# Products nobody reads in TensorE's silences around the norms and the attention, and two small products moved

**Profile.** How to read it: one execution, slowest core, us unless ns; L and a number is a source line. 1 busy time by engine, 2 the same in 40 slices (tenths; PEclk the granted TensorE clock), 3 DMA queues, 4 the chain that set the end, 5 groups by cost and what they waited for, 6 DMA issues and landing times. The chain is left out here.

```text
span 2587.4 us, 116220 instructions
## 1 busy us (share of the span) xinstructions
PE 2495.7 (96%) x46044; PEld 2393.6 (93%) x46044; DVE 1801.5 (70%) x5718; ACT 1228.4 (47%) x2642; POOL 348.4 (13%) x523
## 2 busy tenths in 40 slices
PE   1899999999999999999899999999999999998999
PEld 1299999999999999999899999999999999997883
DVE  7966666666666666677666666666666666777996
ACT  0766663222233333377666642222333333676887
POOL 1520000000000000066100000000000000644545
PEclk9999999999999999999999999999999999998999
DMA  7810001222450000087700012222700000440006
GB/s 272 216 50 0 0 0 43 60 60 61 94 48 0 0 5 0 0 260 163 199 1 0 0 29 61 61 61 75 80 0 0 0 0 0 114 114 2 4 4 260
DMA packets 324014, 155.11 MB, mean 60 GB/s; under 512 B 155473, under 2 KB 319826, under 8 KB 319826
## 3 DMA queue, kind: packets, MB, share of 16 engines
q1 hardware_dynamic: 321600, 153.41, 23.0%
q10 hardware_dynamic: 2322, 0.53, 0.1%
HBM read 70.00 MB, written 50.33 MB: 47 GB/s over the span
## 5 line engine op out<-in xcount | busy, mean ns | idle before, releaser
L947 PE MATMUL banks<-x_row,w_taps 128*64 128x124 f32 (+2 forms) x40640 | 2200.5, 270 | 5.9 <-DVE x_row L1198 3.9
L947 PEld LDWEIGHTS banks<-x_row,w_taps 128*64 128x64 f32 x40640 | 2198.6, 135 | 7.9 <-issue 5.0
L1207 DVE SCALAR_TENSOR_TENSOR x_row<-banks,sweep_nbias,biased_row 128x128 f32<-128x128 f32 x2032 | 713.0, 351 | 716.6 <-PE banks L947 691.9
L696 ACT ACTIVATE biased_row<-state,sweep_bias 128x256 f32 (+1 forms) x762 | 512.7, 673 | 1041.2 <-DVE state L1210 606.9
L692 ACT ACTIVATE biased_row<-state,aff,gn_a 128x64 f32 (+1 forms) x1016 | 364.5, 429 | 183.9 <-DVE state L1216 181.0
L1210 DVE SCALAR_TENSOR_TENSOR state<-banks,sweep_nbias,biased_row 128x128 f32 (+1 forms) x1016 | 443.3, 436 | 0.0
L580 POOL TENSOR_TENSOR state<-state,stripe_a 128x256 f32<-128x256 f32 x96 | 66.9, 737 | 1982.6 <-DVE state L1210 1968.6
L1216 DVE SCALAR_TENSOR_TENSOR state<-banks,sweep_nbias,biased_row 128x64 f32 (+1 forms) x1016 | 236.8, 274 | 0.1
L1216 DVE SCALAR_TENSOR_TENSOR turn_ring<-banks,sweep_nbias,biased_row 128x64 f32<-128x64 f32 x1016 | 236.7, 274 | 0.0
L999 PEld LDWEIGHTS banks<-stripe_b,state 64*64 64x64 f32 x2048 | 81.8, 245 | 14.1 <-issue 14.1
L999 PE MATMUL banks<-stripe_b,state 64*64 64x112 f32 x2048 | 93.3, 320 | 0.0
(11 more groups left out here) (149 smaller groups left out, 927.2 us busy)
## 6 DMA issues: line engine op xcount, KB each, us to landing
state<-turn_ring SPq DMA_DIRECT2D x512, 64.0 KB, 1.9
resid<-state SPq DMA_DIRECT2D x94, 256.0 KB, 3.9
state<-x_in SPq DMA_DIRECT2D x16, 1024.0 KB, 20.6
stripe_a<-resid SPq DMA_DIRECT2D x32, 512.0 KB, 5.3
stripe_b<-resid SPq DMA_DIRECT2D x32, 512.0 KB, 5.4
out_y<-state SPq DMA_DIRECT2D x16, 1024.0 KB, 4.1
res<-resid SPq DMA_DIRECT2D x32, 256.0 KB, 7.3
resid<-state SPq DMA_DIRECT2D x16, 512.0 KB, 6.5
```

Of the source, the lines that this page charges most:

```text
L696: nc.scalar.activation(as_cells(n, biased_row[:, k, :, :]), cells(n, slice(0, B), i, k, g), ACT.Identity, bias=sweep_bias[:, n:n + 1]).the ...
L947: last = nc.tensor.matmul(out_ps[blk, :, lo:hi], w_taps[:, n % 2, s, blk], x_row[c][src][:, :, s + lo:s + hi], start=at == 0, stop=at == T ...
L1207: nc.vector.scalar_tensor_tensor(x_row[c][par][:, :, 2:2 + HALF], ps, nb, br, ALU.max, ALU.add).then_inc(row_ready[c], 1)
```

**Old kernel.**

| what | value |
|---|---|
| median of 3 runs | 2589.78 us (2588.08 to 2590.45) |
| the profiled execution's own time | 2589.27 us |
| its span | 2587.4 us |
| TensorE (PE) busy | 2495.7 us, 96% |
| VectorE (DVE) busy | 1801.5 us, 70% |
| ScalarE (ACT) busy | 1228.4 us, 47% |
| GpSimd (POOL) busy | 348.4 us, 13% |
| mean granted TensorE clock | 0.991 |
| convolution products (L947) | 2200.5 us in 40640 instructions |
| key and value products (L999) | 93.3 us in 2048 instructions |
| unread products (L853) | 96 instructions (two for each product) |

**Reference program.**

```python
x = x + L0(_gn(x))   # group norm, 64x64 product, relu, 64x64 product, residual
x = x + L1(_gn(x))   # 4 sweeps: down, up, right, left
x = x + L2(_gn(x))   # 4 sweeps again, other weights, no bias
x = x + L3(_gn(x))   # attention without softmax, then a gelu feed-forward

def step(prev, row):                      # one row of a sweep, 127 rows in turn
    new = row + relu(conv1d_9taps(prev, w, b))
    return (new, new)

# L3
k = layernorm(k, kln_w, kln_b); v = layernorm(v, vln_w, vln_b)    # per head, 8 wide
kv = einsum('bhnd,bhne->bhde', k, v) / N
av = einsum('bhnd,bhde->bhne', q, kv)
h1 = gelu((av + x) @ o1_w.T + o1_b); out = h1 @ o2_w.T + o2_b + x
```

**Patch.** It adds unread products behind the first feed-forward (18), behind each layer of sweeps (23) and at several points of the attention, raises those behind the statistics of a layer from 4 to 8 and those ahead of the last feed-forward from 1 to 4. `keep_warm` takes the bank to write into as an argument. The products of `uv` with `wq` and with `o1_t` go ahead of the key and value tiles, in place of one unread product there; the third, with `q_col`, stays ahead of tile 2. On VectorE the copies of those products (`mixing_weights`) go from ahead of the first group sum to behind the second. The gram tail first waits for tile 61 to have been copied, as its unread products write into that tile's bank.

```diff
-    WARM_ENDS = 1
-    WARM_STATS, WARM_BLOCK, WARM_SWEEP, WARM_TURN = 4, 5, 4, 16
+    WARM_FFN, WARM_LAYER = 18, 23
+    WARM_FOLD, WARM_MASK, WARM_MIX, WARM_ENDS = 6, 5, 3, 4
+    WARM_GRAM = {1: 6, 2: 1, 3: 1}
+    WARM_STATS, WARM_BLOCK, WARM_SWEEP, WARM_TURN = 4, 5, 8, 16
...
-            def keep_warm(products):
+            def keep_warm(products, spare=bank[5]):
                 for _ in range(products):
-                    nc.tensor.matmul(bank[5][:, 0:P], gmats[:, 0, :], ones[:].bitcast(F32), start=True, stop=True)
+                    nc.tensor.matmul(spare[:, 0:P], gmats[:, 0, :], ones[:].bitcast(F32), start=True, stop=True)
...
             for n in range(NS):
                 if n % 4 == 0:
+                    keep_warm(WARM_LAYER if n else WARM_FFN, bank[1])
                     stat_products(n > 0)
                     keep_warm(WARM_SWEEP)
                 sweep(n)
                 if n % 4 == 1:
                     keep_warm(WARM_TURN)
+            keep_warm(WARM_LAYER, bank[1])
             stat_products(True)
...
             nc.tensor.matmul(bank[4][:, 0:B * KVN], ones[0:C, :].bitcast(F32), kvb_all[0:C].rearrange("p b n -> p (b n)"), start=True, stop=False)
+            keep_warm(WARM_FOLD)
             pe.wait_ge(weights_folded, 1)
...
-            keep_warm(WARM_ENDS)
+            nc.tensor.matmul(bank[6][:, 0:C], uv[:, 0, :], wq[:], start=True, stop=True)
+            nc.tensor.matmul(bank[6][:, C:2 * C], uv[:, 1, :], o1_t[0:C, :], start=True, stop=True)
...
                 if n == KV_BANKS - 1:
                     operands()
-                    nc.tensor.matmul(bank[6][:, 0:C], uv[:, 0, :], wq[:], start=True, stop=True)
-                    nc.tensor.matmul(bank[6][:, C:2 * C], uv[:, 1, :], o1_t[0:C, :], start=True, stop=True)
...
+            pe.wait_ge(kv_copied, KV_TILES - 2)
             for n in range(KV_TILES - GRAM_LAG, KV_TILES):
+                keep_warm(WARM_GRAM.get(n - KV_TILES + GRAM_LAG, 2), bank[3])
                 gram(n)
             nc.tensor.matmul(bank[3][:, 0:B], o1_dup[:].rearrange("p r n -> p (r n)"), gn_c[0:C, :], start=True, stop=False)
+            keep_warm(WARM_MASK)
             operands()
...
             last.then_inc(small_product_done, 1)
+            keep_warm(WARM_MIX)
             operands()
...
             for n in range(KV_TILES):
                 kv_sum(n)
+                if n == SCALE_LAG - 1:
+                    mixing_weights()
                 if n >= SCALE_LAG:
                     kv_scale(n - SCALE_LAG)
```

More of the change, by code:

```diff
@@ L1324, in _, with mixing_weights @@
                 ins = nc.vector.tensor_scalar(o1_a[:, b, :], o1_t[:], gn_a[:, b:b + 1], None, ALU.mult)
[L1325 to L1330, removed]
+            def mixing_weights():
+                gq[0] += 1
+                dve.wait_ge(small_product_done, gq[0])
+                nc.vector.tensor_copy(q_ext[:, :, 0:P].rearrange("p b (r n) -> p b r n", r=2),
+                                      bank[6][:, 0:C].unsqueeze(1).unsqueeze(1).to_broadcast([P, B, 2, C]))
+                nc.vector.tensor_scalar(v_o1[:], bank[6][:, C:2 * C].unsqueeze(1).to_broadcast([P, 2, C]), 1.0 / N_PIX, None, ALU.mult)
+                link(nc.vector.tensor_copy(q_ext[:, :, P], bank[6][:, 2 * C:2 * C + B]))
             def kv_sum(n):
```

**Estimate beforehand.** TensorE was taken to bound the sweeps, losing time at 1.2 GHz after silences; gains of 2.3 (first feed-forward), 0 (second layer), 4.1 (attention) and 3.4 us (attention's end, last feed-forward) sum to 9.8 us, giving 2580.0 us, range 2576 to 2586.

**After the run.** The kernel needs nearly the same time, 0.18% less.

The change took 2583.86 us against 2588.7 us before, 18 runs of each: a ratio of 0.9982 with a 95% interval of 0.9975 to 0.9989, so 4.8 us faster.

The account below looks back on a forecast made before the run.

Parts of the forecast that it names:

- At the second layer the same head start meets a wait for a DMA that the clock doesn't move: 0.: Second layer: the head start runs into a 2.85 us DMA wait that the clock doesn't move, gain 0.
- The end follows the last feed-forward.: Kernel's end: no term of its own; the whole 9.8 us sum was carried through to 2580.0 us.
- 4.1 us at the attention.: Attention's opening: 1.2 us from small and bias products, 1.4 us from first tiles, 1.5 us from earlier products and later copies.
- The order: Attention, up to the group sums: products earlier and VectorE's copies behind the second sum give 1.5 us.
- The small products ahead of it and the bias product: Attention's opening: these products no longer run at half clock, worth 1.2 us.
- the 0.5 us that I had counted: Attention: the six products ahead of the folded bias product may overstay by about 0.5 us, already counted.
- The first tiles: Attention's first tiles: no longer at half clock, worth 1.4 us.
- 1.4 us at the end of the attention, 2.0 us in the last feed-forward's opening.: Last gram tiles and three small dependent products 1.4 us; 16 matmuls at half clock about 2.0 us; together 3.4 us.
- 2.3 us behind the first feed-forward.: Behind the first feed-forward: 1.4 us from the first sweep's opening, about 0.9 us from three small products.
- The three small products: Behind the first feed-forward: each 0.59 us at half clock, together worth about 0.9 us.
- The other side: Filled silences: clock falls anyway, 23 products run 2 to 4 us past their operands per site, 2594 us; slower given 0.04.

Follow-up runs that it names:

- the fillings only: Whole change with the two moved products and VectorE's copies put back, all added unread products kept: 2585.8 us against 2588.73 (ratio 0.9990).
- the moves alone: Whole change without any added unread products, only the two moved products and VectorE's later copies: 2586.12 us against 2588.73 (ratio 0.9991).

**Why the prediction was half right.**

The forecast was 9.8 us of gain, to 2580.0 us; measured were 4.8 us, to 2583.9 us, inside the range of 2576 to 2586. The direction was right and the size twice too large: I had given 0.85 to a gain of over 0.2%, and it was 0.18%, with an interval that reaches from 0.11 to 0.25%.

**The main cause of the outcome.** The filled silences and the new order bring 7.6 us in the trace, and 3.9 us of that are given back at two places where the kernel waits for a DMA and not for TensorE: 2.85 us at the wait in the second layer and just behind it, 1.06 us in the last output transfer. Both costs go away when the products at the second layer are left out (2578.7 and 2578.9 us in two sets of runs), and also when all of them stay and 50 more are put at the very start (2579.2 us). The second of these shows that the work of the products there is not what hurts; they hurt by where they put other things, the end of TensorE's silence and its 16 KB code loads. The clock alone is not the cause: with the wait filled too, so that it held there, the kernel took 2582.4 us. How sure the part of the code loads is differs by place. At the last transfer a load that was put there by 27 products at the start, with none at the second layer, brought the cost back (5.2 us). At the second layer that same load missed the transfer by 0.2 us, so there it rests on ten traces that agree, and on the 50 products that moved all loads at once.

Term by term, the places that the forecast counted brought 6.9 us in the trace instead of 9.8, and 1.8 us of what is missing there lies at the attention's opening. Costs that it had at nothing came to 3.2 us (0.50 and 1.65 at the second layer, 1.06 at the end). A turn of the sweeps gained 2.36 us unasked and hides most of that. Small shifts elsewhere lost 0.6 us, and 5.5 us are left, of which the medians show 4.8.

**"At the second layer the same head start meets a wait for a DMA that the clock doesn't move: 0."** This is the step that failed. I took the wait as a floor that swallows a gain. It did swallow the head start of 0.70 us, but the layer also lost 2.15 us against the kernel before, in two ways.
- The clock was held up to the wait, TensorE then stood 2.56 us, and the clock fell behind the stand, for 3.4 us in which real rows ran: 1.65 us. Before, it had fallen in the silence of the statistics and was back before the stand. With ten unread products in the stand there was no fall, and the rows behind lost 0.28 us. The stand alone doesn't decide it: with the fillings only, TensorE stood 2.39 us there and no fall followed. The Trainium skill has this pattern in "TensorE: Matmul & The Clock Gate", section "HAM oscillation - how this bites in real kernels": a wait for a DMA between stretches of products lets the clock fall, and the next stretch starts slow. The trace agrees in that the clock fell to 0.50 behind the stand of 2.56 us, some 1.1 us after TensorE had resumed; the stand of 2.39 us without a fall shows that it need not come.
- The wait itself ended 0.50 us later behind the layer's first store. ScalarE waits there for a 96 KB transfer back into `state`. In the kernel before, a block of TensorE's code was already loaded while it was in flight, and it landed in 3.4 us; with the whole change it landed in 3.9 us. In the four kernels whose load came at another time it landed in 2.5 to 2.7 us.

**"The end follows the last feed-forward."** I had let every gain ahead of the end through to it. The last transfer took 4.9 us instead of 3.9, with a code load in its time; in the seven traces without one there it took 3.8 or 3.9 us. With the fillings only, which has one, it took 4.9 us, and in the kernel where 27 products at the start put a load into it, 5.2 us. That is 1.06 us of the missing gain.

**"4.1 us at the attention."** The trace shows 2.3 us. The order was sized well: 1.5 us were forecast, 1.87 us measured, both with the fillings and without them. The small products ahead of it and the bias product were to give 1.2 us and gave 0.4: six unread products ended 0.95 us behind the operand of the bias product, nearly twice the 0.5 us that I had counted. The first tiles were to run at full clock; it fell for 3.4 us over them. In the kernel with 50 more products at the start, where it held, that stretch gave 2.86 us, which is the 1.4 and 1.5 us of the forecast. So that term was right on a condition that was not met. Why the clock fell is open: with the same products in the attention it was at half for 3.4 to 13.6 us in four traces and not at all in two, both with products added at the start. Two ahead of the bias product instead of six were no cure: 2583.1 us.

**"1.4 us at the end of the attention, 2.0 us in the last feed-forward's opening."** 1.24 and 1.49 us. Right in kind; the second too high because only the products shrink with the clock (3.69 to 1.95 us); the following weight load then stood 0.86 us for ScalarE.

**"2.3 us behind the first feed-forward."** 1.85 us. VectorE's fourth row step of the sweep came 1.44 us sooner behind TensorE's first convolution, near the forecast's 1.4, but that estimate was misread from its rows: 8 of the 56 matmuls were of the unread products, and the other 48, worth 2.3 us, took about 4.0, which would have given 1.7. The three small products gave 0.41 us rather than 0.9. They shrink from 0.59 to 0.39 us, but VectorE and ScalarE stand between them.

**What no term had: the turn.** In the kernel before, in the second layer's turn, a load of TensorE's code fell among the transfers of the turn; TensorE stood 2.37 us, and the clock fell. With the fillings the load comes elsewhere, the stand is 1.65 us and the clock holds: 2.36 us. Seven more kernels with fillings show the same, and the kernel with the moves alone, whose load lies where it was, does not. So the forecast's nearness to the measured time owes something to chance.

**The other side** (the clock falls between thin products and the fillings run past their operands, 2594 us) did not come: TensorE still waited 0.34 to 0.36 us for the statistics' operands behind all three long fillings. Its price was also low by its own figures: all at half clock, 23 products of 0.5 us are 11.5 us against a silence of 5.6, some 6 us too many and not 2 to 4.

**What to carry to other kernels.**

Filling a silence pays where the products behind it are what the kernel waits for. Where a DMA sets the pace soon after, holding the clock up to that wait can move the fall behind it, into work that counts: leave such a silence alone, or fill the wait as well. Unrolled filler is also code, and moves every later code load of its engine: after any change of an engine's instruction count, look in the DMA packets for where the loads fall, against the transfers that something waits for, before the change's own merit is judged; a filler at an idle start is a cheap way to shift them.

**What the runs showed of the hardware that I had not expected.**

**Code loads are DMA traffic that a kernel can feel.** TensorE's code came in 16 KB blocks, 50 of them before and 52 after, each taking 0.88 to 1.63 us. The Trainium skill, "Runtime: NRT & Kernel Launch", section "Instruction fetch mechanics", says that the code comes in 16 KiB blocks over a DMA queue of the engine's own and that the cost of a block is mostly hidden. The trace agrees on the size. On the cost it does not agree everywhere: the second half of the 96 KB transfer that ScalarE waits for in the second layer landed in 3.4 to 4.0 us in six traces with a load in flight and in 2.5 to 2.7 us in four without, and the last output transfer in 4.9, 4.9 and 5.2 us with a load and in 3.8 or 3.9 in seven without. SyncE felt it too: the second issue of the store that follows that transfer kept it busy for 1.05 to 1.78 us in the six and for 0.51 us in the four. The DMA among the second layer's turn's transfers in the kernel before and in that after, both from 1798 to 1804 us:

```profile
q8 instruction: 1, 0.02, 1.1%
...
state<-turn_ring SPq DMA_DIRECT2D x4, 64.0 KB, 2.3
```

```profile
state<-turn_ring SPq DMA_DIRECT2D x5, 64.0 KB, 1.9
```

The first is the kernel before, with the load and a median landing of 2.3 us; the second is the kernel after, without it and with 1.9 us. By what way a load delays a transfer (the same engine of the 16, or the order in which it serves them) stays open.

**The scatter of the change's runs goes with its clock.** Its 18 runs reach from 2579.9 to 2587.3 us, and their mean granted clocks run with them: 0.999 at 2579.9 and 2581.2 us, 0.998 from 2582.4 to 2583.9, 0.996 or 0.997 from 2584.0 to 2587.3. The profiled run shows two falls (second layer, attention); where the slower runs had more stays open. The kernel before scatters less, 2586.3 to 2590.5 us, with 0.991 or 0.992 where its clock was listed.
